# Recommendation tower on 8 cores: seven more warm-up products, five early f1 loads, chunk 0's banks of blocks 3 and 4 two positions later

## What was changed

Seven more products on zeros are issued ahead of the first real work. All five first f1 pieces are loaded as soon as chunk 0's gathers have landed; before, two of them were issued after chunk 1's writes to scratch. Chunk 0 gets its own order of banks, in which the two ScalarE banks of f1's group 1 for blocks 0 and 1 come at positions 4 and 5 (before, at 7 and 9), and those of blocks 2 and 3 begin at position 6 instead of 4; the layer-0 products of run 1 move from behind positions 1 and 2 to behind positions 3 and 4. The third f1 piece is rounded by ScalarE ahead of the first c0, and its low half is made by VectorE ahead of run 1's products. GpSimd makes the low half of the first f1 piece in place of the first low half of run 0, which goes to VectorE. GpSimd issues chunk 2's gathers before the low halves of f1's fourth and fifth pieces instead of after them.

```diff
--- before.py
+++ after.py
@@ -59,14 +59,15 @@
 BANKS1 = GROUPS1 * BLOCKS
 RING = 6
 SUMS, SUMS_OWN = 6, 5
-WARM = 22
+WARM = 29
 KEEP_WARM = 3
-F1_EARLY, F1_NEXT = 3, 5
-F1_POOL = (3, 4)
+F1_EARLY = 5
+F1_POOL = (0, 3, 4)
 F1_AT = {3: 4, 4: 6, 5: 12, 6: 14, 7: 19}
 
 
 OWNER = "AADDAADADAADADAADADADADADADADAAD"
+OWNER_FIRST = "AADDAAADADADADAADADADADADADADAAD"
 
 OWNER_LAST = "AAADADAD" "ADADADAD" "AAADDAAD" "ADDADAAD"
 
@@ -80,7 +81,7 @@
 POOL_GATHER = (0, 1, 2, 3)
 POOL_FINISH, LAST_POOL_FINISH = (1, 1), (4, 5)
 
-POOL_LO = [(0,), (0, 2)] + [()] * LAST
+POOL_LO = [(), (0, 2)] + [()] * LAST
 
 LAST_HALVE, LAST_Z1, LAST_Z1_LOW, LAST_Z1_ADD, LAST_ZT, LAST_TURN, LAST_KEEP = 11, 20, 22, 26, 27, 30, 31
 LAST_FINISH = (18, 24, 29)
@@ -95,8 +96,11 @@
        "D": [(h, k + x) for h, k in sorted(_twos[_half:], key=lambda two: _half % 2 and two == _twos[_half])
              for x in range(2)]}
 BANKS = [(who, *_of[who][OWNER[:i].count(who)]) for i, who in enumerate(OWNER)]
+_first = [(h, 2 * p) for p in range(2) for h in (0, HPB)]
+_of["A"] = [(h, k + x) for h, k in _first + _twos[len(_first):_half] for x in range(2)]
+BANKS_FIRST = [(who, *_of[who][OWNER_FIRST[:i].count(who)]) for i, who in enumerate(OWNER_FIRST)]
 BANKS_LAST = [(who, i % GROUPS1 * HPB, i // GROUPS1) for i, who in enumerate(OWNER_LAST)]
-BANK = [BANKS] * LAST + [BANKS_LAST]
+BANK = [BANKS_FIRST] + [BANKS] * (LAST - 1) + [BANKS_LAST]
 
 
 MACS, SCALED, RANK = {}, {}, {}
@@ -270,7 +274,7 @@
         TOWER_IN = 16 * 5
 
 
-        f1_order = sorted(range(GROUPS1), key=lambda g: min(i for i, (_, h, _) in enumerate(BANKS) if h == g * HPB))
+        f1_order = sorted(range(GROUPS1), key=lambda g: min(i for i, (_, h, _) in enumerate(BANKS_FIRST) if h == g * HPB))
 
         def w1_group(g):
             return slice(g * HPB, (g + 1) * HPB)
@@ -315,9 +319,6 @@
                 for twice in range(2):
                     sp.dma_start(scratch[c, twice * F:(twice + 1) * F].rearrange("f (k x) -> k f x", k=BLOCKS),
                                  emb[:, c]).then_inc(scratch_in, 16)
-                if c == 1:
-                    for n in range(F1_EARLY, F1_NEXT):
-                        load_f1(n)
                 sp.wait_ge(scratch_in, 32 * c)
                 if c >= 2:
                     sp.wait_ge(e4_in, 16 * (c - 1))
@@ -343,7 +344,7 @@
             for c in range(1, CHUNKS):
                 spread(c)
                 if c == 1:
-                    for n in range(F1_NEXT, GROUPS1):
+                    for n in range(F1_EARLY, GROUPS1):
                         load_f1(n)
             load_tower()
             sp.wait_ge(y_ready, 1)
@@ -404,22 +405,26 @@
                     nc.gpsimd.tensor_tensor(c1[:, c % 2], s[:, :, 0], s[:, :, 1],
                                             ALU.add).then_inc(c1_ready, 1)
 
+            def low_f1(n):
+                hs = w1_group(f1_order[n])
+                pool.wait_ge(f1_hi, n + 1)
+                nc.gpsimd.tensor_tensor(f1l[:, hs], w1_raw[:, hs], f1h[:, hs].bitcast(F32),
+                                        ALU.subtract).then_inc(f1_lo_pool, 1)
+
             pool.wait_ge(rows_in, 16)
             nc.gpsimd.tensor_tensor(table_row[:], rows_sb[:, 0], rows_sb[:, 1], ALU.add).then_inc(rows_ready, 1)
             pool.wait_ge(rows_ready, 1)
             for c in range(2):
                 for j in range(GATHERS):
                     gather(c, j)
+            low_f1(F1_POOL[0])
             for r in range(2):
                 for item in POOL_LO[r]:
                     sub(r, item)
-            for n in F1_POOL:
-                hs = w1_group(f1_order[n])
-                pool.wait_ge(f1_hi, n + 1)
-                nc.gpsimd.tensor_tensor(f1l[:, hs], w1_raw[:, hs], f1h[:, hs].bitcast(F32),
-                                        ALU.subtract).then_inc(f1_lo_pool, 1)
             for j in range(GATHERS):
                 gather(2, j)
+            for n in F1_POOL[1:]:
+                low_f1(n)
             for c in range(CHUNKS):
                 if c < LAST:
                     for item in POOL_LO[c + 2]:
@@ -604,11 +609,11 @@
             high_f1(0)
             keep_e4(1)
             high_f1(1)
+            high_f1(2)
             round_c0(0)
             keep_ecol(0)
             round_tile(1, 0)
             keep_e16(1)
-            high_f1(2)
             for item in range(1, TILES0):
                 round_tile(1, item)
             round_16(1)
@@ -797,22 +802,19 @@
             for item in range(TILES0):
                 product(0, item)
             product_16(0)
-            for item in range(1, TILES0):
+            for item in range(TILES0):
                 sub(0, item)
             lo_16(0)
-            low_f1(0)
             product(1, 0)
             low_c0(0)
             low_f1(1)
+            low_f1(2)
             for item in range(1, TILES0):
                 product(1, item)
             product_16(1)
             sub(1, 1)
             sub(1, 3)
             lo_16(1)
-            for n in range(2, F1_EARLY):
-                if n not in F1_POOL:
-                    low_f1(n)
             for c in range(CHUNKS):
                 iteration(c)
             sum_last_block()
@@ -930,10 +932,10 @@
                                 contract_lo(c + 2, item)
                         if i == PE_16 + late:
                             contract_16(c + 2)
-                    if c == 0 and i == 1:
+                    if c == 0 and i == 3:
                         for item in range(TILES0):
                             contract_hi(1, item)
-                    if c == 0 and i == 2:
+                    if c == 0 and i == 4:
                         for item in range(TILES0):
                             contract_lo(1, item)
                         contract_16(1)
```

## The program it belongs to

```python
x0 = e                                   # (b, 32 fields, 32 dims)
for W in (filter_0, filter_1):           # (32*32, 128), (32*128, 128)
    z = einsum('bhd,bmd->bhmd', x0, prev).reshape(b, h * m, d)
    cur = relu(einsum('bpd,pn->bnd', z, W[0]))
    prev = cur
result = concatenate(outs, axis=1).sum(-1)      # (b, 256)
h = maximum(concatenate([result, dense_ctx]) @ W_top1 + b_top1, 0)
y = maximum(h @ W_top2 + b_top2, 0) @ W_top3
```

## The kernel as it stood

| what | value |
|---|---|
| median of 3 executions | 241.11 us (240.8 to 241.66) |
| profiled execution, its own time | 241.21 us |
| span of its slowest core | 239.4 us |
| spans of the 8 cores | 236.6 to 239.4 us |
| PE busy | 230.4 us, 96% |
| VectorE (DVE) busy | 214.0 us, 89% |
| ScalarE (ACT) busy | 201.5 us, 84% |
| GpSimd (POOL) busy | 156.1 us, 65% |

### Profiler output for the unedited kernel

The page is one execution under the profiler, slowest core; times in us unless marked ns, Lnnn a source line. Parts: engine busy times, 40 slices in busy tenths (PEclk is TensorE's granted clock), DMA queues, the critical chain, the costliest instruction groups (busy, mean ns, idle before and its releaser), DMA issues.

```text
span 239.4 us, 3877 instructions; the slowest of 8 cores (236.6 to 239.4 us)
## 1 busy us (share of the span) xinstructions
PE 230.4 (96%) x1024; PEld 183.1 (76%) x1024; DVE 214.0 (89%) x589; ACT 201.5 (84%) x685; POOL 156.1 (65%) x118
## 2 busy tenths in 40 slices
PE   7599999996999999999999999999999999999996
PEld 6496877784777888788878887788878887888785
DVE  2489999969999899989998999989998999779971
ACT  4368999894979997999889997999799988998951
POOL 3742589645698657892798369863748165897950
PEclk9979999999999999999999999999999999999999
DMA  4256935995968399549927695939881355780000
GB/s 89 61 131 195 254 90 86 197 289 117 249 135 167 83 222 202 103 103 221 242 51 137 121 258 110 175 75 212 207 161 36 68 90 107 181 208 0 0 3 0
DMA packets 19727, 32.53 MB, mean 136 GB/s; under 512 B 3001, under 2 KB 9658, under 8 KB 19706
## 3 DMA queue, kind: packets, MB, share of 16 engines
q0 software_dynamic: 7856, 15.21, 36.4%
q1 hardware_dynamic: 11706, 16.50, 23.4%
q10 hardware_dynamic: 144, 0.59, 0.9%
HBM read 16.69 MB, written 0.92 MB: 74 GB/s over the span
## 4 chain that ended last, share of the span: by engine, by line
PE 78%; DMA 10%; POOL 3%; issue 3%; DVE 2%; ACT 2%; SPq 1%; ACTq 0%
PE ring L918 21%; PE ring L920 21%; PE ring L919 21%; DMA eshift<-scratch 4%; DMA emb<-in_table,table_row 3%; POOL emb L357 3%; PE acc L896 3%; PE acc L890 2%; PE acc L891 2%; DMA scratch<-emb 2%; DMA rows_sb<-in_rows 1%; PE ring L1031 1%; DVE acc_dve L701 1%; PE ring L879 1%; PE ring L874 1%
## 5 line engine op out<-in xcount | busy, mean ns | idle before, releaser
L701 DVE SCALAR_TENSOR_TENSOR acc_dve<-ring,ecol,acc_dve 128x128 f32<-128x128 f32 x392 | 107.0, 338 | 5.0 <-ACT acc_pool L538 3.4
L918 PE MATMUL ring<-f1l,c0h 128*128 128x512 f32 x256 | 102.6, 401 | 2.6 <-DVE acc_dve L701 1.9
L920 PE MATMUL ring<-f1h,c0l 128*128 128x512 f32 x256 | 100.8, 394 | 0.0
L919 PE MATMUL ring<-f1h,c0h 128*128 128x512 f32 x256 | 100.8, 394 | 0.0
L538 ACT ACTIVATE scaled_t<-ring,ecol 128x128 f32<-128x128 f32 x318 | 93.2, 426 | 8.7 <-PE ring L920 8.4
L918 PEld LDWEIGHTS ring<-f1l,c0h 128*128 128x128 f32 x256 | 48.2, 188 | 18.0 <-DVE acc_dve L701 3.9
L920 PEld LDWEIGHTS ring<-f1h,c0l 128*128 128x128 f32 x256 | 48.1, 188 | 11.2
L919 PEld LDWEIGHTS ring<-f1h,c0h 128*128 128x128 f32 x256 | 48.2, 188 | 10.3
L389 POOL DMA_DIRECT2D acc_pool<-scaled_t x30 | 31.5, 1071 | 23.7 <-ACT scaled_t L538 23.6
L357 POOL DMA_INDIRECT emb<-in_table,table_row x32 | 36.5, 1141 | 8.1 <-issue 7.5
L538 ACT ACTIVATE acc_pool<-ring,ecol 128x128 f32<-128x128 f32 x112 | 38.0, 424 | 0.0
(11 more groups left out here) (119 smaller groups left out, 236.6 us busy)
## 6 DMA issues: line engine op xcount, KB each, us to landing
acc_pool<-scaled_t POOLq DMA_DIRECT2D x18, 512.0 KB, 5.1
eshift<-scratch SPq DMA_DIRECT2D x28, 256.0 KB, 5.7
acc_pool<-scaled_t POOLq DMA_DIRECT2D x12, 256.0 KB, 7.1
e<-scratch SPq DMA_DIRECT2D x42, 64.0 KB, 5.5
w_raw<-in_w SPq DMA_DIRECT2D x8, 256.0 KB, 4.1
e<-scratch SPq DMA_DIRECT2D x7, 256.0 KB, 4.7
acc_pool<-w_raw POOLq DMA_DIRECT2D x3, 512.0 KB, 4.8
scratch<-emb SPq DMA_DIRECT2D x14, 64.0 KB
```

Of the source, the lines that this page charges most:

```text
L701: nc.vector.scalar_tensor_tensor(out=acc, in0=t, scalar=e, in1=acc, op0=ALU.mult, op1=ALU.add).then_inc(mac_done, 1)
L918: pe.matmul(o, ch, f1l[:, h:h + HPB], start=True, stop=False)
L919: pe.matmul(o, ch, f1h[:, h:h + HPB], start=False, stop=False)
L920: pe.matmul(o, cl, f1h[:, h:h + HPB], start=False, stop=True).then_inc(filled, 1)
```

## Timing with the edit

The edit cost 2.2% of the run time.

The changed kernel takes 246.56 us (245.67 to 249.02) against 241.38 us of the kernel before: the ratio is 1.0215, 95% interval 1.0158 to 1.0271. It is 5.2 us slower, where 2.2 us faster was forecast. The spans of its eight cores are 241.4 to 243.9 us in the profiled execution (245.70 us); before, 236.6 to 239.4 us.

What follows compares the result with a forecast made beforehand. TensorE was taken to bound the kernel almost everywhere, so only removing its idle or half-clock time counts. The terms 0.9 - 0.6 + 1.9 = 2.2 us took 241.11 to 238.9 us, range 237.3 to 240.9 us.

Steps and rivals of the forecast that it cites:

- The two positions more before blocks 3 and 4 only hide a small wait: Chunk 0's order of banks: starting blocks k = 2 and 3 two positions later was given no cost in the sum.
- The third f1 piece ahead of the first c0: Chunk 0: its low half (0.68 us) on VectorE before the products that free the ring's banks; 0.6 us given back.
- The warm-up products: Start: seven more fill most of TensorE's idle time, the half-clock dip goes, VectorE then sets the pace; 0.9 us gained.
- The gathers sooner: Chunk 2's gathers on GpSimd go some 7 us sooner; TensorE's 1.93 us stall after 56.2 us goes, 1.9 us gained.
- The forecast's own worst case: Dip stays, early f1 loads delay the third piece and ScalarE, stall is a VectorE-GpSimd collision: 241.9 us; slower given 0.08.

## Review

### Why the prediction was wrong

**The main cause.** The change made the kernel 5.2 us slower (246.56 against 241.38 us) because the new order of chunk 0's work makes VectorE and ScalarE, which both work in the order that the program gives them, stand idle; VectorE, busy 15.94 of the 16 us from 30 to 46 us in the kernel before, has no slack there to make it up. With the old order of banks, the old place of run 1's products and the old place of the third f1 piece, and all else changed, the kernel took 241.22 us, a ratio of 0.9995 to the kernel before run beside it. The order of banks by itself costs 1.0% or 2.4 us (ratio 1.0095 with it, 0.9995 without it), and the places of run 1's products and of the third piece together cost 1.2% or 2.9 us (1.0215 against 1.0095).

**"The two positions more before blocks 3 and 4 only hide a small wait": this step failed.** So the forecast had it, about the later place of chunk 0's banks for the third and fourth block of columns: it was put in the sum at nothing, from TensorE's side alone. VectorE's third bank adds to the sum that ScalarE has to start for the third block. ScalarE now does two more banks ahead of that start, of 1.03 us each, and the rounding of the fourth f1 piece (0.52 us), which kept its place behind position 4: VectorE waits 2.2 us instead of 0.4 us before that bank, on every core. From there on VectorE is busy nearly without a break until 46 us in both kernels (12.36 of 12.36 us on core 2, 20.07 of 20.14 us on core 5 before), so it doesn't catch up there; TensorE, whose ring of six banks it helps to empty, idles 2.8 of 16 us between 30 and 46 us where it idled 0.1 us. With run 1's products and the third piece put back the idle time was still 2.35 us on core 0, and with the order of banks put back as well it was 0.1 us on the same core, VectorE's wait 0.4 us, and the kernel 2.4 us faster: that shows the cause. How much of it the rounding of the fourth piece makes was not tried apart.

**The layer-0 products of chunk 0's second half of columns (run 1) later: not priced at all.** They moved on TensorE only. ScalarE still rounds run 1's c0 right behind its first bank, and VectorE makes the low half before its first, so both wait until TensorE has done five banks instead of three, and the contraction: on core 2, 5.3 and 5.5 us instead of the 0.8 and 0.3 us on core 5 before. With these products put back alone the kernel had the ratio 1.0141 instead of 1.0215. Moving the two waits instead had 1.0139.

**The third f1 piece ahead of the first c0: right in kind, too small in size.** The sum had 0.6 us for its low half on VectorE. On core 2 the second bank starts 1.45 us later than on core 5 before, at 20.79 us: the third load has held ScalarE 1.32 us ahead of the first c0, and the two low halves take 1.82 us where the one of before took 0.68 us. Whether the two further early loads held the third one back was not tried apart; from issue to landing the f1 pieces took 6.2 us in the median on this core, and 4.1 us on core 5 before. The rest was not in the sum: after this idle time TensorE ran at or near 1.2 GHz from 18.4 to 26.0 us (6.8 us busy at a granted clock of 0.50 to 0.58), an estimate of 3 us lost (half of that work at 0.50, a little less at 0.57 and 0.58). With the third piece put back alone, cores 4 to 7 kept the full clock all through and their mean span fell by 2.6 us, that of cores 0 to 3 by 1.2 us; the ratio was 1.0133. That the half clock would go with the idle time ahead of it was the forecast's own idea; it was used for 12.5 us and not for 18.4 us.

**The warm-up products: right on four cores, wrong for the kernel.** The half clock at 12.5 us went, and in the kernel before with 29 products alone cores 4 to 7 had their first c0 low half 0.8 us sooner, near the 0.9 us of the sum. But the kernel took 242.95 us, ratio 1.0056: the spans of cores 4 to 7 did not move (237.2 against 237.3 us), and cores 0 to 3 had it 1.0 us later and became 1.1 us longer. These mostly decide the time: in 29 executions of the kernel before, run beside the experiments, the slowest core was one of them 21 times, and core 5 once. The forecast read core 5, the slowest of its profile, in which cores 0 and 1 had no half clock to win. And it took the seven products to fit into TensorE's idle time: in the changed kernel all 29 last to 11.2 us on cores 0 and 1, and the first real product starts there at 11.05 and 11.04 us, where before it started at 10.66 and 10.25 us. In the changed kernel part of the 0.9 us is also missing since GpSimd now makes the first piece's low half (15.12 us, for 1.41 us) while VectorE makes its last low piece: this takes 1.38 instead of 0.42 us, and the product that needs it starts at 16.86 instead of 17.19 us. The slower operation begins inside GpSimd's and ends just behind it. By the Trainium skill, page "SBUF — State Buffer", section "Who interferes with whom", a VectorE instruction with two inputs in SBUF contends with a GpSimd instruction that reads SBUF, over ports that are locked for one at a time. The trace agrees: VectorE starts 0.31 us behind GpSimd and ends 0.28 us behind it, at 16.81 us.

**The gathers sooner: the mechanism fits, the size was read off one core.** Chunk 2's gathers start at 22.49 instead of 29.37 us, 7 us sooner as forecast, and TensorE's idle time after 46 us, up to 60 us and from 56.2 to 100 us, is gone in the changed kernel: 14.00 of 14 and 43.80 of 43.80 us busy, where it was 12.05 and 41.87 us. In the changed kernel this alone proves little, since TensorE now has its idle time earlier. With the three orders put back it is gone too, but for 0.2 and 0.5 us on one core, and the kernel had the ratio 0.9995 against 1.0056 of the warm-up products alone, 1.5 us. That it is near the 1.9 us of the sum is in part luck: these were the idle time of core 5, the largest of eight, and on cores 0 to 3 it was 0 to 1.10 us. That run also holds the five early loads and GpSimd's other share, which were not tried apart, so the worth of the gathers alone is not shown.

**The forecast's own worst case** was 241.9 us. It had the third piece ahead of the first c0 in it, but neither the order of banks nor the wait for run 1's products, and so missed by 4.7 us.

**What stays open.** Why cores 0 to 3 stand at the start with 29 warm-up products, beyond the later end of these. ScalarE of core 1 waits 2.9 us there before its first copy of the spread embeddings, and in the changed kernel 4.35 us for something that the profile gives only as another core or an unknown queue, while the TensorE products that it reads end 2.6 and 3.3 us earlier by the record. The five early loads aren't needed for it, as the kernel with the warm-up alone has it with three. A cause was not found. Nor was the new kernel with its three orders put back run with 22 warm-up products, which would tell whether the 1.1 us of cores 0 to 3 can be had on top. How the 2.9 us divide between run 1's products and the third piece is known only by each edit alone (0.74% and 0.8%), whose intervals overlap.

### What to carry to other kernels

When an item moves in one engine's order, look up every other engine that waits for it in its own order, and price the whole stand of each, not only the wait of the engine that bounds the kernel: an engine at 89% busy has no slack in the stages where it is at 100%. Ask of a change in the order of shared sums which engine must write first. And where the slowest of eight cores sets the time, read a gain at the start from all of them: what only some cores lose, only these can win.

### What the runs showed of the hardware

- The half clock is not a matter of the first microseconds only. It came behind idle time of TensorE: at 12.5 us after 2.43 us of idling up to 11.1 us in the kernel before (core 5, clock 0.50), at 18.4 to 26.0 us in the changed one (core 2, 0.50 to 0.58, after 0.97 of 2.4 us busy), and with 29 warm-up products at 58 us on core 7 (0.50, after 1.42 of 4 us busy). Not all idle time was followed by it: core 5 of the kernel before idled 1.95 of the 14 us from 46 to 60 us at a clock of 1.00. With 29 warm-up products cores 4 to 7 had none at the start.
- One short VectorE operation (32x256) took 1.38 instead of 0.42 us beside a GpSimd operation of 1.41 us, on seven of the eight cores; on core 0, where it began 0.16 us ahead of GpSimd's, it took 0.42 us.
- Cores 0 to 3 and 4 to 7 answered the same edit (29 instead of 22 warm-up products) with opposite signs at the start, in one profiled execution: the first c0 low half 1.0 us later on the first four in the mean, 0.8 us sooner on the others.
